# All eight tiles of masked products turned by VectorE and DMAs, a shorter normalising chain, a third bank for the down products, and the x tiles queued first

**Profiler page.** One profiled execution on the slowest core, in us unless ns is written; L12 is line 12 of the kernel. 1 busy time (PEld: TensorE's weight loads), 2 busy tenths in 40 slices (PEclk: granted clock), 3 DMA queues, 4 the chain that ended last, 5 costly groups with the idle time before them and its releaser, 6 DMA issues.

```text
span 295.2 us, 4245 instructions
## 1 busy us (share of the span) xinstructions
PE 282.4 (96%) x1463; PEld 236.8 (80%) x1463; DVE 227.8 (77%) x475; ACT 136.2 (46%) x221; POOL 81.9 (28%) x81
## 2 busy tenths in 40 slices
PE   6599999999999999999999997999999899999995
PEld 6499987888788888888888986888678688788895
DVE  2977168899969999797999894795483786788872
ACT  1368274579489000287667534666680221122200
POOL 3007400057720021100002242350145355155500
PEclk9889999999999999999999999999999999999999
DMA  7926992000190032506668998995978999966621
GB/s 243 354 81 245 322 409 95 0 1 3 38 347 0 2 107 81 205 2 221 99 98 168 191 362 298 361 373 174 279 210 225 233 250 273 334 209 206 205 87 36
DMA packets 63672, 54.81 MB, mean 186 GB/s; under 512 B 36432, under 2 KB 46528, under 8 KB 63648
## 3 DMA queue, kind: packets, MB, share of 16 engines
q1 hardware_dynamic: 59232, 41.89, 46.4%
q0 software_dynamic: 4416, 12.63, 13.8%
HBM read 37.67 MB, written 16.83 MB: 185 GB/s over the span
## 4 chain that ended last, share of the span: by engine, by line
PE 76%; DMA 12%; DVE 4%; SPq 4%; ACT 2%; issue 1%; POOL 0%; DVEq 0%; ACTq 0%
PE bank L1232 21%; PE bank L1234 20%; PE bank L1233 20%; PE bank L1341 7%; DMA slot_y<-y_sb 6%; PE bank L1350 3%; DMA x_end<-x 3%; SPq L387 2%; DMA xgT<-slot_y,slot_of 2%; PE bank L1313 2%; DMA s<-x 2%; PE bank L1388 1%; ACT y_sb L697 1%; PE bank L1242 1%; SPq L401 0%
## 5 line engine op out<-in xcount | busy, mean ns | idle before, releaser
L1232 PE MATMUL bank<-w_high,xnT_high 128*128 128x512 f32 (+2 forms) x192 | 72.3, 377 | 0.6 <-DVE xnT_low L777 0.5
L1234 PE MATMUL bank<-w_high,xnT_low 128*128 128x512 f32 (+2 forms) x192 | 72.1, 376 | 0.0
L1233 PE MATMUL bank<-w_low,xnT_high 128*128 128x512 f32 (+2 forms) x192 | 72.0, 375 | 0.0
L1232 PEld LDWEIGHTS bank<-w_high,xnT_high 128*128 128x128 f32 x192 | 36.4, 189 | 6.8 <-DVE xnT_low L777 1.1
L595 ACT ACTIVATE act_junk<-mag_rows,cur 128x1376 bf16<-128x1376 f32 x25 | 36.1, 1443 | 12.4 <-DVE cur L973 6.6
L1233 PEld LDWEIGHTS bank<-w_low,xnT_high 128*128 128x128 f32 x192 | 36.5, 190 | 5.7
L1234 PEld LDWEIGHTS bank<-w_high,xnT_low 128*128 128x128 f32 x192 | 36.5, 190 | 5.5
L1232 PE MATMUL bank<-w_high,sdT_high 128*128 128x512 f32 (+3 forms) x99 | 37.0, 374 | 1.9 <-DVE sdT_low L1168 1.9
L1234 PE MATMUL bank<-w_high,sdT_low 128*128 128x512 f32 (+3 forms) x99 | 36.6, 370 | 0.0
L1233 PE MATMUL bank<-w_low,sdT_high 128*128 128x512 f32 (+3 forms) x99 | 36.5, 369 | 0.0
L757 ACT ACTIVATE mix_g<-mix_g 128x512 f32<-128x512 f32 x8 | 5.1, 632 | 52.3 <-DVE mix_g L1185 52.3
(11 more groups left out here) (203 smaller groups left out, 511.1 us busy)
## 6 DMA issues: line engine op xcount, KB each, us to landing
turned<-s SPq DMA_DIRECT2D x24, 172.0 KB, 4.5
slot_y<-y_sb SPq DMA_DIRECT2D x1, 4096.0 KB, 17.3
slot_y<-y_sb SPq DMA_DIRECT2D x16, 256.0 KB, 5.0
s<-turned SPq DMA_DIRECT2D x6, 640.0 KB, 5.9
s<-w_gate_t SPq DMA_DIRECT2D x2, 1024.0 KB, 11.9
xn_rows<-mag_rows SPq DMA_DIRECT2D x1, 2048.0 KB, 9.1
w_raw<-w_up_t SPq DMA_DIRECT2D x2, 1024.0 KB, 6.7
w<-expert_w SPq DMA_DIRECT2D x4, 512.0 KB, 4.6
```

The source lines that it names most:

```text
L1232: TE.matmul(dst, stat_high, mov_high, start=first, stop=False)
L1233: TE.matmul(dst, stat_high, mov_low, start=False, stop=False)
L1234: return TE.matmul(dst, stat_low, mov_high, start=False, stop=last)
```

**Old kernel.**

| | before |
|---|---|
| time, median of 3 runs | 299.52 us (296.3 to 300.59) |
| profiled execution, its own time | 297.23 us |
| profiled execution, span | 295.2 us |
| TensorE busy | 282.4 us (96%) |
| VectorE busy | 227.8 us (77%) |
| ScalarE busy | 136.2 us (46%) |
| GpSimd busy | 81.9 us (28%) |
| DMA packets, bytes | 63672, 54.81 MB |

**Task.**

```python
xn = _layernorm(x, axis=-1)
s = silu(xn @ w_gate.T)
s = where(|s| is among the k smallest of its row, 0, s)     # k = 688
s = (s * (xn @ w_up.T)) @ w_down.T
y = sum over the two chosen experts e of  gate_e * ((silu(xn @ w1_e + b1_e) * (xn @ w2_e + b2_e)) @ w3_e + b3_e)
z = (silu(xn @ sw1 + sb1) * (xn @ sw2 + sb2)) @ sw3 + sb3
out = x + s * silu(y + z)
```

**Modification.** TURNED goes from 6 to 8, so that all eight tiles take the way through VectorE and DRAM, and transpose_products is removed. In the last stage the order of the sync queue's issues changes, the down product rotates over three banks, two tiles are split ahead of the loop and the others after the finish of a tile (SPLIT_AFTER), and the shared expert's part of tile 2 comes behind its down product. At the start, x comes in four parts with all of tiles 0 to 3 queued ahead of the gate weights, the square root takes epsilon as its bias, the correction behind it has one step less, TensorE makes three more products ahead of the first real work, and the transposes of tiles 2 and 3 stand in the middle of the second gate unit. One multiplication of the experts' stage (mul_h) moves inside the search of the largest counted values.

```diff
-    X_PARTS = ((0, 2), (2, HALF), (HALF, NT))
+    X_PARTS = ((0, 2), (2, 3), (3, HALF), (HALF, NT))
-    WARM = 14
+    WARM = 17
-    TURNED = 6
+    TURNED = 8
...
-        DOWN_BANKS, Z_BANKS = (3, 6), (7, 4)
+        DOWN_BANKS, Z_BANKS = (3, 6, 5), (7, 4)
+        SPLIT_AFTER = {0: 3, 2: 4, 3: 5, 4: 6, 5: 7}
...
             load_x(0)
             load_x(1)
+            load_x(2)
             sp.dma_start(wg_last, ...).then_inc(gate_w_loaded[LAST], 16)
-            load_x(2)
+            load_x(3)
...
                 sp.dma_start(out[t * P:(t + 1) * P, :], o_sb[:, t % 2, :]).then_inc(out_stored[t % 2], 16)
-                if t == 0:
-                    store_turned(5)
+                if t + 2 < NT:
+                    sp.dma_start(x_end[:, t % 2, :], x[(t + 2) * P:(t + 3) * P, :]).then_inc(x_again[t % 2], 16)
                 if t + 4 < TURNED:
                     load_turned(t + 4)
-                if t + 2 < NT:
-                    sp.dma_start(x_end[:, t % 2, :], x[(t + 2) * P:(t + 3) * P, :]).then_inc(x_again[t % 2], 16)
+                if t + 5 < TURNED:
+                    store_turned(t + 5)
...
             def ln_root(b):
-                act.wait_ge(S["ln_var"], b + 1)
-                nc.scalar.activation(ln[:, 1, ...], ln[:, 0, ...], ACT.Sqrt).then_inc(S["ln_root"], 1)
+                act.wait_ge(S["ln_var"], (b + 1) * HALF)
+                nc.scalar.activation(ln[:, 1, ...], mv[:, b * HALF:(b + 1) * HALF, 1],
+                                     ACT.Sqrt, bias=eps1[:]).then_inc(S["ln_root"], 1)
...
+            product_high(1)
+            product_high(2)
             for t in range(NT):
-                if t + 1 < NT:
-                    product_high(t + 1)
                 act.wait_ge(S["mix_ready"], t + 1)
                 if t >= 1:
                     act.wait_ge(S["o_ready"], t)
                 nc.scalar.activation(g, mix, ACT.Silu).then_inc(S["g_ready"], 1)
+                if t in SPLIT_AFTER:
+                    product_high(SPLIT_AFTER[t])
...
                 step(V.reciprocal(r, r))
-                step(V.tensor_tensor(u, r, r, ALU.mult))
+                step(V.scalar_tensor_tensor(u, r, -0.5, r, ALU.mult, ALU.mult))
                 step(V.tensor_tensor(u, u, var, ALU.mult))
-                step(V.tensor_scalar(u, u, -0.5, 1.5, ALU.mult, ALU.add))
-                step(V.tensor_tensor(r, r, u, ALU.mult))
+                step(V.scalar_tensor_tensor(r, u, 1.5, r, ALU.add, ALU.mult))
...
-            mul_h(4, 0)
-            largest_counted(1, 3, lambda: mul_h(5, 1))
+            largest_counted(1, 3, lambda: mul_h(4, 0))
+            mul_h(5, 1)
...
-            for t in range(NT):
-                if t + 1 < NT:
-                    product_low(t + 1)
-                mix_experts(t)
-                if t < NT - 1:
-                    finish(t)
+            product_low(1)
+            mix_experts(0, lambda: product_low(2))
+            for t in range(NT - 1):
+                if t >= 1:
+                    mix_experts(t)
+                finish(t)
+                if t in SPLIT_AFTER:
+                    product_low(SPLIT_AFTER[t])
+            mix_experts(NT - 1)
             finish_last()
...
                 for k in range(HC):
+                    if k == HC // 2:
+                        for later in in_middle:
+                            transpose_rows(later)
...
-                if n == 1:
-                    for later in range(2, HALF):
-                        transpose_rows(later)
...
-                if TURNED <= t + 1 < NT:
-                    transpose_products(t + 1)
-                if t >= 1:
+                if t == 1 or t >= 3:
                     shared_third(t)
-                if t >= 2:
-                    pe.wait_ge(S["o_ready"], t - 1)
+                if t >= 3:
+                    pe.wait_ge(S["o_ready"], t - 2 if t < NT - 1 else t - 1)
...
+                if t == 2:
+                    shared_third(2)
```

More of the change, by code:

```diff
@@ L142, in gated_block_kernel @@
         zero1 = sb("zero1", [P, 1])
+        eps1 = sb("eps1", [P, 1])
         stats = sb("stats", [P, NT, 6])
@@ L233, in gated_block_kernel @@
         o_sb = y_sb
-        names = """const_ready x_loaded0 x_loaded1 x_loaded2 router_loaded gate_w_loaded0 gate_w_loaded1 gate_w_loaded2 b3_loaded
+        names = """const_ready x_loaded0 x_loaded1 x_loaded2 x_loaded3 router_loaded gate_w_loaded0 gate_w_loaded1 gate_w_loaded2 b3_loaded
             up_w_loaded0 up_w_loaded1 up_w_loaded2 shared_loaded down_w_loaded0 down_w_loaded1 down_w_loaded2 down_w_loaded3
@@ L246, in gated_block_kernel @@
             up_psum su_ready s_turned turned_stored0 turned_stored1 turned_stored2 turned_stored3
-            turned_loaded0 turned_loaded1 turned_loaded2 sdT_psum sdT_high_ready sdT_split down_psum z_psum yk_loaded0 yk_loaded1 bk_loaded0 bk_loaded1
+            turned_loaded0 turned_loaded1 turned_loaded2 sdT_high_ready sdT_split down_psum z_psum yk_loaded0 yk_loaded1 bk_loaded0 bk_loaded1
             x_again0 x_again1 mix_ready g_ready o_ready out_stored0 out_stored1 dve_step""".split()
@@ L270, in gated_block_kernel @@
         gate_bank = lambda n: bank[(n - 1) % NP_ if n else 5]
-        DOWN_BANKS, Z_BANKS = (3, 6), (7, 4)
+        DOWN_BANKS, Z_BANKS = (3, 6, 5), (7, 4)
+        SPLIT_AFTER = {0: 3, 2: 4, 3: 5, 4: 6, 5: 7}
         def product_rows(t, q):
             first, n = 4 * q * P, (min(4 * q + 4, IC) - 4 * q) * P
-            return turned_back(t)[:, first:first + n] if t < TURNED else bank[q][:, 0:n]
+            return turned_back(t)[:, first:first + n]
         LAST_BANKS = (6, 5)
@@ L473, in _ @@
             pool.memset(zero1[:], 0.0).then_inc(S["const_ready"], 1)
+            pool.memset(eps1[:], EPS).then_inc(S["const_ready"], 1)
             pool.memset(zero_list[:], 0).then_inc(S["const_ready"], 1)
@@ L476, in _ @@
             pool.iota(iota_i[:], [[1, LISTED]], base=0, channel_multiplier=0).then_inc(S["const_ready"], 1)
-            pool.wait_ge(S["const_ready"], 6)
+            pool.wait_ge(S["const_ready"], 7)
             pool.affine_select(out=ident[:], in_=ident[:], compare_op=ALU.not_equal, fill=1.0, base=0,
@@ L603, in ln_root @@
             def ln_root(b):
-                act.wait_ge(S["ln_var"], b + 1)
-                nc.scalar.activation(ln[:, 1, b * HALF:(b + 1) * HALF], ln[:, 0, b * HALF:(b + 1) * HALF],
-                                     ACT.Sqrt).then_inc(S["ln_root"], 1)
+                if b == 0:
+                    act.wait_ge(S["const_ready"], 9)
+                act.wait_ge(S["ln_var"], (b + 1) * HALF)
+                nc.scalar.activation(ln[:, 1, b * HALF:(b + 1) * HALF], mv[:, b * HALF:(b + 1) * HALF, 1],
+                                     ACT.Sqrt, bias=eps1[:]).then_inc(S["ln_root"], 1)
             def transposed_high(t):
@@ L738, in product_high @@
                     cols = slice(4 * q * P, min(4 * q + 4, IC) * P)
-                    if t >= TURNED:
-                        act.wait_ge(S["sdT_psum"], 3 * (t - TURNED) + q + 1)
                     nc.scalar.activation(sdT_high[:, t % 2, cols], product_rows(t, q), ACT.Copy
@@ L796, in row_scales @@
                 for t in range(b * HALF, (b + 1) * HALF):
[L797 to L801, removed]
+                    V.bn_aggr(mv[:, t, :], stats[:, t, :]).then_inc(S["ln_var"], 1)
+                dve.wait_ge(S["ln_var"], (b + 1) * HALF)
                 var, r, u = (ln[:, q, b * HALF:(b + 1) * HALF] for q in range(3))
+                step(V.tensor_scalar(var, mv[:, b * HALF:(b + 1) * HALF, 1], EPS, None, ALU.add))
                 dve.wait_ge(S["ln_root"], b + 1)
                 step(V.reciprocal(r, r))
-                step(V.tensor_tensor(u, r, r, ALU.mult))
+                step(V.scalar_tensor_tensor(u, r, -0.5, r, ALU.mult, ALU.mult))
                 step(V.tensor_tensor(u, u, var, ALU.mult))
-                step(V.tensor_scalar(u, u, -0.5, 1.5, ALU.mult, ALU.add))
-                step(V.tensor_tensor(r, r, u, ALU.mult))
+                step(V.scalar_tensor_tensor(r, u, 1.5, r, ALU.add, ALU.mult))
             def normalise(t):
@@ L823, in _ @@
             last_low(3)
+            transposed_low(1)
             normalise(2)
             normalise(3)
-            transposed_low(1)
             for t in range(2):
@@ L837, in _ @@
                 transposed_low(t)
-            dve.wait_ge(S["const_ready"], 8)
+            dve.wait_ge(S["const_ready"], 9)
             step(V.tensor_scalar(rank_e[:], iota_i[:, 0:E], -1.0, float(E), ALU.mult, ALU.add))
@@ L1169, in product_low, with mix_experts @@
                                     sdT_high[:, t % 2, cols].bitcast(F32), ALU.subtract).then_inc(S["sdT_split"], 1)
-            def mix_experts(t):
+            def mix_experts(t, between=lambda: None):
                 b = t % 2
@@ L1180, in mix_experts @@
                 step(V.scalar_tensor_tensor(mix, bk[1][:, b, :], val[1][:, t:t + 1], mix, ALU.mult, ALU.add))
+                between()
```

(11 more changed lines are left out.)

**Effect.** Slower: a run takes 2.2% more time than it did.

| | before | after |
|---|---|---|
| time, median | 299.52 us (296.3 to 300.59) | 306.4 us (303.36 to 311.33) |
| ratio after / before | | 1.0223, 95% interval 1.0143 to 1.0304 |
| profiled execution, span | 295.2 us | 301.5 us |
| TensorE busy | 282.4 us | 282.4 us |
| VectorE busy | 227.8 us | 235.6 us |

The kernel became slower by 2.2%; the interval leaves open whether the loss is over 2%. The DMAs move 5% more bytes in 22% more packets. The two spans differ by 6.3 us, and the last stage gives all of it: from the first down product to the end it takes 81.1 us before (214.11 to 295.2) and 88.0 us after (213.54 to 301.5).

A forecast was written before the change was run, and what follows sets the result against it. The prediction took TensorE, busy 96% of the span, to bound nearly all of it. Its terms, 1.0 + 1.2 + 2.4 + 1.6, about 6.2 us, led from 299.5 to 293.2 us, range 289.5 to 297.

The forecast's parts named there:

- the 2.4 us of transposes: At the end, the 22 transposes of tiles 6 and 7 leave TensorE: 1.20 us a tile, 2.4 us gained together.
- VectorE's slack: VectorE's two added turns were said to lie where it has slack; no cost was put on them.
- a crowded sync queue: Last stage: tiles 6 and 7 crowd sync queue and DMAs, last two products wait about 4 us each, time about 301 us.
- TensorE's waits for split products: Three waits of TensorE, 1.9 us in all, should mostly go; 1.6 us taken as gain.
- the normalising chain: At the start, earlier statistics and two short steps fewer should bring the first work forward by 1.0 us together.
- Tile 2 of x, queued alone: At the start, about 0.6 us of VectorE's statistics reading should move earlier.
- two steps fewer: At the start, two short steps leave the normalising chain, at about 0.2 us each.
- TensorE's clock at the start: Three more warm-up products and a 1 us shorter gap keep the clock up through some ten projections; 1.2 us gained.

**Why the prediction was wrong.**

The prediction was 293.2 us, faster by about 2% (its terms add up to 6.2 us, which from 299.5 gives 293.3), with a range up to 297 us. The kernel took 306.4 us, slower by 2.2%.

**Main cause.** Turning tiles 6 and 7 by VectorE and DMAs instead of TensorE puts 11008 more packets of 128 bytes through the DMAs in the last stage, and this made the kernel slower. A tile's four stores hold the sync queue for 8 to 10 us, and with landing and load a turned tile comes every 13 to 16 us, while TensorE uses one every 9.2 us. The last one landed at 284.89 us and the end followed 16.6 us later. With the two tiles given back to TensorE and all else of the change kept, the kernel took 300.04 us, beside 298.55 us for the kernel before on the same chip. With the same bytes of tiles 4 to 7 stored as whole rows of 5504 bytes (so that the last products were of other data), it took 297.31 us, beside the same 298.55 us. With each tile's stores issued ahead of the load, so that no store waits for another to land, it stayed at 307.39 us. So the small packets are the cause; of the queue's order the runs show only that this other one does not help, as it puts the loads behind more stores. The runs do not separate whether the packets are limited in the DMA engines or in the queue that issues them: the engines are 97 to 106% busy from 230 to 270 us by the profile's measure, but with whole rows they are 88 to 99% busy there too, moving 292 to 308 GB/s instead of 221 to 276. The Trainium skill, DMA: Bandwidth & Descriptors, in its section Specifications, puts the smallest transfer for full rate at 512 bytes; the trace agrees in direction, with 2.2 to 3.4 us of the queue for a tile in rows of 5504 bytes and 7.8 to 9.9 us in pieces of 128.

**The step that failed** is the one that took the 2.4 us of transposes as gain and priced the way that replaces them (VectorE turns the tile, DMAs store it in pieces and load it back) only by VectorE's slack, the queue and the DMAs at nothing. VectorE's slack was real: in the experts' stage, where it does the two added turns, TensorE stayed busy for all of 190 to 210 us. The transposes did leave. But the prediction named a crowded sync queue only as what could go the other way, at 301 us with two waits of about 4 us each, and gave slower by over 2% a chance of 7%. The rows to price it were there, in the sync queue's timeline of the kernel before (start us, us held, what):

```profile
224.05 9.21 SPq L387 DMA_DIRECT2D turned<-s  x4
...
234.92 7.36 SPq L387 DMA_DIRECT2D turned<-s  x4
```

The stores of tiles 4 and 5 held the queue for 9.21 and 7.36 us, close to the 9.2 us of a whole tile on TensorE, with landing and load still to come. Even the 301 us was too small. TensorE's waits were 3.68 and 1.56 us, but VectorE had stood still in front of the same splits, so that its last addition came 4.7 us behind TensorE instead of 0.9, and the clock, once TensorE had stood idle, was granted at 0.89 from 270 to 285 us.

**TensorE's waits for split products, 1.6 us of gain expected.** The two long waits of the kernel before did go: tile 2 was split before the experts' gathered rows came, and no x tile was late. They were outweighed by the new ones, and the sum rose from 1.9 to 5.6 us. With tiles 6 and 7 on TensorE, 1.6 us of such waits stayed, 1.4 of them in front of the transposes.

**The start, 1.0 us expected from the normalising chain.** Tile 2 of x, queued alone, brought the statistics 0.8 us forward, where 0.6 was expected. The shorter chain did not arrive: the square root got a second wait in front of it, for the constant, and ScalarE's table load of 1.28 us moved from 0.80 us to behind the statistics, at 7.45 us. The square root also got a bias operand, and no run separates the two. With a constant's square root put ahead of the waits, the stretch from aggregation to the first normalised tile fell from 2.97 to 1.69 us, so two steps fewer are worth 0.2 us (1.87 before), not 0.4. The Trainium skill, ScalarE: Activation LUTs, in its section What ACT_TABLE_LOAD costs, states about 1283 ns for the load itself; the trace shows 1.28 us.

**TensorE's clock at the start, 1.2 us expected.** This part worked: the granted clock was 1.00 from 15 to 20 us against 0.87, with 0.78 us of idle time ahead of the first transposes instead of 2.57. The idle time shrank by the warm-up products, which ran to 9.77 us instead of 7.69; the chain did not help, as the transposes began 0.3 us later. From the first product to the fifth gate unit TensorE took 9.3 us instead of 10.6, and it was 1.0 us ahead there (21.94 against 22.96 us). Of that 0.5 us was left at the experts' stage, where TensorE waits for a y tile's store to land (180.89 against 181.37 us). In the kernel with tiles 6 and 7 on TensorE a head start of 1.35 us was gone at the same wait. In these two runs a gain ahead of a wait that a DMA ends was only as large as what that DMA left of it.

**What to carry to other kernels.**

Price a transfer that replaces engine work by the time it holds its queue and its packets take, read from the same transfer where the kernel already does it, and compare that with the period of the consumer: here 13 to 16 us a tile against 9.2. A tile that comes too late can cost more than the consumer's wait: VectorE, which waited for it in program order, ended 4.7 us behind TensorE instead of 0.9. When an activation gets another wait ahead of it, look where its table load lands in the trace.

**What the runs showed of the hardware.**

- A store of 172 KB in pieces of 128 bytes holds the sync queue for 1.9 to 2.5 us on average in the last stage (four in 7.8 to 9.9 us), and in rows of 5504 bytes for 0.55 to 0.86 us. This comes ahead of the 4 to 7 us to landing. It is not a fixed price of such a store: four of the same size in a row from 159.86 us held the queue for 0.30, 0.66, 1.05 and 1.45 us.
- The clock at the start after idle times ahead of the first transposes: 0.87 from 15 to 20 us after 2.57 us, 0.90 after 2.25 us, and 1.00 after 0.78 us. In the other four kernels run here, after 0.72, 1.27, 1.67 and 1.74 us, it was 1.00. Only these cases were seen.
- The landing of the same x tile at the start varied from one execution to another: its statistics started at 7.49 us in one and at 6.26 us in another, with the same issues ahead of it.
